# Reordering the sixteen groups of a causal attention stage by size

### Which function is being tuned?

```python
x = x + attn_a(layernorm(x))        # sliding window, 16 heads of 16
x = x + ffn(layernorm(x))           # 256 x 256
x = x + attn_b(layernorm(x))        # causal, 16 heads of 16: the stage that is changed
x = x + ffn(layernorm(x))

# attn_b, x is (4, 2048, 256):
q = split_heads(x @ Wq) + pos ; k = split_heads(x @ Wk) + pos ; v = split_heads(x @ Wv)
scores = einsum('bhqd,bhkd->bhqk', q, k) * 256 ** -0.5
scores = where(causal_mask, -max, scores)
out = einsum('bhqk,bhkd->bhqd', softmax(scores), v) @ Wo
```

### Which lines change?

The groups of head group 0 keep their ascending order. The other three head groups were each worked through whole, descending, ascending, descending. Now the groups g = 3 and g = 2 of head groups 1, 2 and 3 come first, and then g = 1 and g = 0 of head groups 1, 2 and 3. What is computed for a group, the number of units and of jobs, the first four groups and the last two stay as they were. The pairs that share a span are still of one head group. The values of heads 8 to 15 are loaded 24 units ahead of the first group that needs them (unit 44), where they were loaded from unit 38 on.

```diff
-CAUSAL_ORDER = [(0, 1, 2, 3), (3, 2, 1, 0), (0, 1, 2, 3), (3, 2, 1, 0)]
+CAUSAL_GROUPS = ([(0, g) for g in (0, 1, 2, 3)] + [(k, g) for k in (1, 2, 3) for g in (3, 2)] +
+                 [(k, g) for k in (1, 2, 3) for g in (1, 0)])
...
         width, n = SPAN_WIDTHS[1], x - WINDOW_SPANS
-        k, first = divmod(n * width, OWN)
-        first = CAUSAL_ORDER[k][first // width * 2] // 2 * width
+        k, g = CAUSAL_GROUPS[2 * n]
+        first = g // 2 * width
...
     groups = ([(k, g) for g in range(QG) for k in range(STEPS)] if windows else
-              [(k, g) for k in range(STEPS) for g in CAUSAL_ORDER[k]])
+              CAUSAL_GROUPS)
...
-    U = len(units) // STEPS
...
+    V_LATE = first_unit[groups.index((STEPS // 2, QG - 1))] - 24
...
-                    if not windows and u is not None and 0 <= u - (U - 2) < QG:
-                        load_v(u - (U - 2), late=1)
+                    if not windows and u is not None and 0 <= u - V_LATE < QG:
+                        load_v(u - V_LATE, late=1)
```

### Where does the old version spend its time?

The page is one execution under the profiler, slowest core; times in us unless marked ns, Lnnn a source line. Parts: engine busy times, 40 slices in busy tenths (PEclk is TensorE's granted clock), DMA queues, the critical chain, the costliest instruction groups (busy, mean ns, idle before and its releaser), DMA issues. The chain is left out here.

```text
span 523.8 us, 14724 instructions; the slowest of 8 cores (512.6 to 523.8 us)
## 1 busy us (share of the span) xinstructions
PE 428.7 (82%) x5802; PEld 258.9 (49%) x5802; DVE 343.5 (66%) x809; ACT 281.7 (54%) x411; POOL 137.8 (26%) x299
## 2 busy tenths in 40 slices
PE   0678947978698634899996999999999999998666
PEld 0678913445465533799991333333334433333245
DVE  3635524554444006999857889899999999875065
ACT  3336531355545603656541245677777778898523
POOL 1322206441122123754300220221540110100156
PEclk9997965587977857999997569799999999999799
DMA  7577988673526331102565202326001010000012
GB/s 216 146 170 187 228 192 138 123 156 60 138 43 147 74 63 44 51 19 86 148 172 155 61 19 62 71 48 152 4 3 25 23 25 1 24 3 11 25 32 72
DMA packets 54301, 44.76 MB, mean 85 GB/s; under 512 B 13656, under 2 KB 48952, under 8 KB 54232
## 3 DMA queue, kind: packets, MB, share of 16 engines
q1 hardware_dynamic: 54232, 43.82, 36.4%
HBM read 26.95 MB, written 13.11 MB: 76 GB/s over the span
## 5 line engine op out<-in xcount | busy, mean ns | idle before, releaser
L1422 ACT ACTIVATE causal_probs<-causal_s_bank 128x1024 f32<-128x1024 f32 (+3 forms) x160 | 138.7, 895 | 43.5 <-PE causal_s_bank L1207 24.4
L1477 DVE TENSOR_REDUCE causal_part<-causal_m_bank 128x1 f32<-128x512 f32 x192 | 118.9, 683 | 10.6 <-PE causal_m_bank L1328 9.1
L1328 PE MATMUL causal_m_bank<-key_rows,query_rows 48*128 48x512 f16 (+1 forms) x320 | 106.4, 396 | 10.0 <-DVE causal_part L1477 4.2
L1207 PE MATMUL causal_s_bank<-query_rows,key_rows 52*128 52x256 f16 (+3 forms) x640 | 99.0, 268 | 1.0 <-DMA query_rows<-causal_top_rows 0.4
L1277 PE MATMUL causal_o_bank<-causal_probs,causal_V 128*17 128x256 f32 (+3 forms) x1280 | 94.1, 369 | 0.7 <-ACT o_sb L1398 0.6
L1467 DVE TENSOR_REDUCE window_part<-window_m_bank 128x4 f32<-128x512 f32 x64 | 41.2, 686 | 51.7 <-PE window_m_bank L1319 51.6
L1473 DVE CUSTOM_DVE_ANT_0 causal_junk<-causal_m_bank,masks 128x256 bf16<-128x256 f32 (+1 forms) x128 | 63.7, 552 | 7.3 <-PE causal_m_bank L1328 6.9
L1207 PEld LDWEIGHTS causal_s_bank<-query_rows,key_rows 52*128 52x128 f16 x640 | 36.6, 96 | 57.0 <-issue 30.0
L1328 PEld LDWEIGHTS causal_m_bank<-key_rows,query_rows 48*128 48x128 f16 x320 | 27.9, 95 | 41.7 <-DVE causal_part L1477 23.2
L301 POOL TENSOR_TENSOR at<-at,inv 64x512 f32<-64x512 f32 (+1 forms) x10 | 17.0, 1696 | 81.6 <-DMA inv<-attn_inv 81.6
L840 PE MATMUL first_qk_bank<-first_xT_q,qkv_a 128*128 128x256 f32 x192 | 30.3, 315 | 9.3 <-DVE first_xT_q L651 9.3
(11 more groups left out here) (160 smaller groups left out, 715.9 us busy)
## 6 DMA issues: line engine op xcount, KB each, us to landing
window_V<-values SPq DMA_DIRECT2D x8, 544.0 KB, 6.2
query_rows<-sided_q_parts SPq DMA_DIRECT2D x12, 192.0 KB, 5.3
key_rows<-sided_k_parts SPq DMA_DIRECT2D x12, 192.0 KB, 5.7
values<-first_v_rows SPq DMA_DIRECT2D x8, 272.0 KB, 5.6
values<-middle_v_rows SPq DMA_DIRECT2D x8, 272.0 KB, 2.8
causal_V<-values SPq DMA_DIRECT2D x8, 272.0 KB, 4.4
X<-in_x SPq DMA_DIRECT2D x8, 256.0 KB, 8.8
sided_q_parts<-first_parts SPq DMA_DIRECT2D x8, 256.0 KB, 6.4
```

Source lines behind the costliest of these rows:

```text
L1207: last = pe.matmul(bank[:, off:GW], KA[rows, at, PAD + kb * P:PAD + (kb + 1) * P], QA[rows, at, PAD + g * GW + off:PAD + (g + 1) * GW], st ...
L1328: last = pe.matmul(bank_of("job", i + a)[:, h * n:(h + 1) * n], QA[rows, at + h, PAD + t * P:PAD + (t + 1) * P], KA[rows, at + h, PAD + c ...
L1422: act.activation(probs[:, u % PROBS, HE * half:HE * (half + 1), off:GW], s_bank[:, n_half % 2, :, off:GW], ACT.Exp, scale=exp_scale).then_ ...
L1477: ins = dve.tensor_reduce(part[:, j, t, c:c + 1], bank[:, 0:n], AX, ALU.max)
```

### What were the times without the change?

| what | us |
|---|---|
| median of 3 runs | 528.56 (525.78 to 529.37) |
| profiled execution | 525.61, span of its slowest core 523.8 |
| spans of the 8 cores | 512.6 to 523.8 |
| PE (TensorE matmul) busy | 428.7 (82%) |
| DVE (VectorE) busy | 343.5 (66%) |
| ACT (ScalarE) busy | 281.7 (54%) |
| POOL (GpSimd) busy | 137.8 (26%) |

### What was predicted before the run?

VectorE was taken to bound the middle, TensorE and ScalarE the part near the end. The changed stretch went from 145.5 to 142.5 us; this 3 us gain, less half a microsecond, gave 526.0 us, range 519.0 to 532.0.

### Faster or slower?

The edit cost 1.6% of the run time.

The kernel became slower: 536.47 us median (533.64 to 536.67) beside 528.32, a ratio of 1.0155 with a 95% interval of 1.0111 to 1.0199.

What follows compares the result with a forecast made beforehand.

Steps and rivals of the forecast that it cites:

- the sum: After the fourth group: 145.5 us before against 142.5 after, a gain of some 3 us.
- a rival: GpSimd holds the next group's negation behind a span's scaling once more, gain lost: 534 us; slower was given 0.15.
- the path to the placed rows: From last maximum to placed rows: 0.4 us exposed now, more with six small groups bunched; half a microsecond taken off.
- VectorE sets the pace in the middle: Middle of the causal phase, 330 to 430 us: VectorE's reductions take 93.8 of 100 us and wait only 5.3 us.
- maxima moved to the end: Maxima go from the middle to where VectorE idles: 0.974 per slot column for 79,900 columns, 0.825 for 54,000.
- priced at 52.5 us: New order, later part: 54,000 slot columns at about 0.97 ns; VectorE alone would need 0.956.
- priced at 90: New order, part after the fourth group: 79,900 slot columns x 0.974 maxima each x 1.16 ns.
- priced at 117.5: Old order, part after the fourth group: 102,900 slot columns x 0.985 maxima each x 1.16 ns.
- at 28: Old order, next 31,000 slot columns at 0.9 ns each, with TensorE and ScalarE as the limit.

### Why was the prediction wrong?

The main cause of the slower time is one new stall of 6 us in group (1,1), made by the order in which GpSimd's program is laid out. GpSimd negates and parts the maxima of a group before TensorE turns them, and it also scales each finished span of the output. The reorder puts the maxima of group (2,1) two slots behind such a scaling, on an engine that works in order; the scaling waits for its inverse sums by DMA until 463.93 us, the negation behind it starts at 465.38 though its input was there at 460.76, and TensorE waits 4.27 us for it. With only that scaling moved behind the maxima, the new order took 527.55 us (0.9985 of before) and group (1,1) 8.2 us instead of 14.5; all other groups stayed as they were, to 0.3 us.

- **The forecast was 526.0 us with a range of 519 to 532, and the change made the kernel slower by 1.1 to 2.0%.** The first step that failed is the term for this wait: the sum put it at nothing, and left it to a rival (GpSimd holds a negation behind a scaling once more, 534 us) with a chance of 0.15. The rival's mechanism was right and its price near (5 us for one more wait; group (1,1) took 5.8 us more). The 5.3 us wait in the trace of before was read as something that happened once. It was a matter of two positions in GpSimd's program, which is laid out by slots (one to a unit of 128 keys): a scaling in slot 157 and the maxima in slot 158, and it stood on all eight cores (5.3 to 5.6 us). Where there were six slots or more between them (101 and 107, 129 and 139) TensorE hardly waited: 1.3 us in all beside that one wait. Laying out the new order shows 133 and 135, one more pair too close; the inverse sums came 4.8 us after the copy that lets them be asked for (459.1 to 463.93), and the maxima were ready 1.7 us after that copy.
- **It looked for the danger mainly in the path to the placed rows (the maxima, turned, are placed by DMA as extra rows of the queries), exposed by the short slots of a small group, and took off half a microsecond.** The wait for the placing was 0.9 us on the slowest core. The stall came while (1,1) ran, eight units before the rows were needed: TensorE's turn of the maxima stands in its stream among the scores of another group, so being late for the turn stops work that does not depend on it. The Trainium skill says in PSUM — Partial Sum Buffer, section "Engine vs sequencer instructions", that the queues of ScalarE, VectorE and GpSimd are strict FIFO and that matmuls start and complete in program order. The trace agrees: the negation began 0.19 us after the scaling, 4.6 us after its input, and TensorE's next score came behind the turn. On GpSimd the trace cannot tell that rule from the kernel's own semaphores, by which a negation also waits for the scaling ahead of it; either way the place in the program decides.
- **It held that VectorE sets the pace in the middle, so that maxima moved to the end, where VectorE idles, would be nearly free, a gain of 3 us.** This step failed too. The sum's pieces, taken as whole groups by the planner's weights: in the new order the six groups from (3,3) to (2,0) were priced at 52.5 us (54,000 columns of slots at 0.97 ns); with the stall taken out they took 56.8 us, and with it 63.1. The five groups ahead of them, from (0,3) on, were priced at 90 and took 86.1. In the old order the nine groups from (0,3) to (2,3) were priced at 117.5 and took 113.7, and (3,3) and (3,2) at 28 and took 28.8. So two errors of about 4 us in the middle cancel between the orders, and the mis-sized 52.5 is what takes the gain away. With the stalls of both orders taken out, the whole changed stretch took 136.6 us in the new order and 136.1 in the old: level.
- **Why the moved maxima were not free.** In the four small groups of head groups 1 and 2 VectorE had 25.0 of 26.0 us in the kernel before and 19.0 of 25.8 in the new order without stalls, so unloading it there gave 0.2 us; TensorE's busy time fell from 25.1 to 23.5 us there, but its short waits rose from 0.7 to 1.8 us, 0.9 of them for the placed rows. In (3,3) and (3,2), which took up the maxima, TensorE went from 28.0 to 30.5 us busy and the time from 28.8 to 31.2: a maximum is a matmul on TensorE before it is a reduction on VectorE, and TensorE was full there. With every unmasked reduction of the old order cut to half its columns, seven middle groups went from 73.7 to 69.1 us while VectorE's busy time there fell by 18.5 us; TensorE then had 67.7 of 69.1 us. A VectorE that is 95% busy and waits little was read as the limit, but TensorE beside it, at 96% in the same stretch, was almost as full. That TensorE is this second limit is read from its busy share and from VectorE's waits for it; no run took work off TensorE.
- **What held.** The maxima did move: VectorE's share in (3,3) and (3,2) rose from 74 to 89%, and in the four small groups it fell from 96 to 74%. The loading of rows and values cost nothing that any wait shows.
- **What stays open.** 6.2 of some 8 us lie in the changed stretch. The other 2 would lie outside it, in stages with the same instructions in the same order, and runs of one kernel differ by as much. They went as well when the one scaling was moved (0.9985 of before), and no run tells whether that is chance.

### What carries over to other kernels?

Before reordering work on engines that run in order, lay out each engine's program in the new order and look for pairs in which an instruction that waits for a DMA stands just ahead of one that another engine needs soon; here a stall of that kind that the trace showed once was a matter of positions, and it came again where the next pair was as close. Put the short, urgent operation first and the one that can wait behind it: one such swap in the old order (a scaling of an output span moved behind the negation of the last group's maxima), with nothing else changed, brought it to 0.989 of its time (0.981 to 0.997), more than the new order was meant to bring. And before work is moved to where one engine idles, see whether another engine that shares the work is full there, as TensorE was here: compare the busy shares of both, or halve the work of the one and see what comes back.

### What did the runs show of the hardware?

A stall cost more than its wait. TensorE waited 4.27 us, from 462.03 to 466.30, with a granted clock of 1.00 before. In windows of 1 us the clock was still 1.00 up to 463, 0.67 from 463 to 464, 0.50 (the lower level, 1.2 GHz) from 464 to 470, 0.92 in the next and 1.00 after that (the columns are the span, its us, the busy us of TensorE, its weight load, VectorE, ScalarE and GpSimd, then the clock; lines cut):

```profile
462.00:463.00 1.00, 0.03 (x4) 0.00 (x0) 0.92 (x7) 0.54 (x1) 0.00 (x0) 1.00 0.40 129
463.00:464.00 1.00, 0.00 (x0) 0.00 (x0) 0.00 (x0) 0.00 (x0) 0.07 (x1) 0.67 0.25 68
464.00:465.00 1.00, 0.00 (x0) 0.00 (x0) 0.00 (x0) 0.00 (x0) 1.00 (x1) 0.50 0.02 4
...
469.00:470.00 1.00, 1.00 (x15) 0.48 (x8) 0.45 (x2) 0.62 (x1) 0.00 (x0) 0.50 0.11 12
470.00:471.00 1.00, 1.00 (x25) 0.74 (x22) 0.91 (x3) 0.48 (x1) 0.00 (x0) 0.92 0.00 0
471.00:472.00 1.00, 1.00 (x23) 0.44 (x18) 0.86 (x4) 1.00 (x2) 0.23 (x1) 1.00 0.00 0
```

So TensorE, busy again from 466.30 on, worked at the lower level up to 470: eight matmuls of one shape took 1.05 us at 468.46 and 0.63 us at 461.40. The group took 5.9 us longer on that core than with the stall removed (14.1 and 8.2 us), so that about 1.6 us came on top of the wait; that all of it is the clock is an inference, no run held the clock. With the stall removed the clock was 1.00 in both windows of 5 us from 460 to 470. The Trainium skill, in TensorE: Matmul & The Clock Gate, section "Part 1: The HAM clock gate", has two levels of the clock, 1.2 and 2.4 GHz; the stretches of 0.50 and 1.00 agree, and 0.83 and 0.98, which the windows of 5 us from 460 and from 470 on give, are means over a change from one level to the other.
